# Sixteen-head attention in one block: weights loaded by the layer ahead, two units' outputs in one transpose, root tables fetched early

### What does this kernel compute?

```python
x = x + attn_b(layernorm(x), ...)

def attn_b(x, q_w, k_w, v_w, q_b, k_b, v_b, out_w, out_b):      # B, S, D = 2, 512, 256; 16 heads of 16
    q = heads(x @ q_w.T + q_b); k = heads(x @ k_w.T + k_b); v = heads(x @ v_w.T + v_b)
    q = apply_rope(q); k = apply_rope(k)
    probs = softmax(q @ k.T * 16 ** -0.5)
    out = merge_heads(probs @ v)
    return out @ out_w.T + out_b
```

### What was edited?

C becomes one block. Its four weight matrices, the two q and k biases and `turn_m` move into a class `FullWeights` that is made before B; B's SyncE issues their transfers behind the last head's weights. `layer_norm` goes; its steps stand at the start of C's block, in two halves: the first half is turned and copied, two parts are projected, then the second half is turned; ScalarE copies the second half ahead of the third bias. `brope` comes in two transfers, the broadcast biases on a semaphore of their own. ScalarE runs a root on one column into a spare tile (`fetch_root_table`) as its last instruction in B and in C. Two units of a sequence share one `o_pair`: the even one scales into 16 of each 32 columns, the odd one into the other 16, and only then the transpose runs; `oT` and `wout` have two groups instead of four. The memset of `c_o_even` goes.

```diff
+def fetch_root_table(k, warm):
+    k.nc.scalar.activation(warm[:], k.eye[:, 0:1], ACT.Sqrt)
...
-    w = np.zeros((BH, 32, D), np.float32)
-    w[:, :BD] = np.asarray(a["b_out_w"]).T.reshape(BH, BD, D)
-    a["b_out_w"] = w.reshape(BT * P, D)
+    w = np.asarray(a["b_out_w"]).T.reshape(BT // 2, 2, 4, BD, D)
+    a["b_out_w"] = np.ascontiguousarray(w.transpose(0, 2, 1, 3, 4)).reshape(BT // 2 * P, D)
...
-def expert_block(k, rep, rows=None, stored=None):
+def expert_block(k, rep, rows=None, stored=None, ahead=None):
...
                 for head in range(HEADS, FH):
                     sp.wait_ge(v_made, (head - HEADS + 1) * B)
                     load(head)
+                if ahead is not None:
+                    ahead.load(sp)
...
                     hidden(n)
+                if ahead is not None:
+                    fetch_root_table(k, ahead.warm)
...
+class FullWeights:
+    def __init__(self, k):
+        sb, self.d = k.sb, k.d
+        self.turn = sb("turn_m", [P, P])
+        self.qk = [sb(f"c_w{n}", [P, DC, BT * P]) for n in "qk"]
+        self.v, self.out = sb("c_wv", [P, DC, D]), sb("c_wout", [P, BT // 2, D])
+        self.bqk = sb("c_bqk", [P, 2, BT])
+        self.warm = sb("warm", [P, 1])
+        self.landed = k.sem("c_in")
+    def load(self, sp):
...
-        layer_norm(k, k.x, nrm, True, loads=constants_and_weights, measured=1)
...
+            @block.sync
+            def _(sp):
+                for m in range(2):
+                    sp.dma_start(brope[:, 2 * m:2 * m + 2], d["c_brope"][:, 2 * m:2 * m + 2]).then_inc(rope_in[m], 16)
+                for dst, name in ((bv, "b_v_b"), (bout, "b_out_b")):
+                    sp.dma_start(dst[:], d[name].rearrange("(a n) -> a n", a=1).broadcast_to([P, D])).then_inc(bias_in, 16)
...
-                pe.wait_ge(c_in, 160)
+                def turn_norm(half):
+                    pe.wait_ge(n_tile, 4 * half + 4)
+                    for c in range(DC):
+                        for t in range(4):
+                            last = nc.tensor.transpose(k.bank[DC * half + c][:, t * P:(t + 1) * P],
+                                                       nrm[:, 4 * half + t, c * P:(c + 1) * P], k.eye[:])
+                        last.then_inc(n_turned, 1)
                 def project(i):
                     j, m, b = parts[i]
+                    pe.wait_ge(n_kept, DC * b + DC)
...
+                turn_norm(0)
+                pe.wait_ge(c_in, 112)
                 project(0)
                 for i in range(NPART):
                     if i + 1 < NPART:
                         project(i + 1)
+                    if i == 0:
+                        turn_norm(1)
...
-                    for j in range(BT):
+                    for j in range(BT // 2):
...
             def _(act):
-                act.wait_ge(c_in, 160)
+                act.wait_ge(n_var, 1)
+                nc.scalar.activation(k.rstd[:], k.rstd[:], ACT.Sqrt).then_inc(n_root, 1)
+                keep_norm(0)
+                act.wait_ge(c_in, 112)
                 for n in range(NPART):
+                    if n == 2:
+                        keep_norm(1)
...
+                fetch_root_table(k, weights.warm)
...
             def _(pool):
                 nc.gpsimd.memset(v[:], 0.0).then_inc(zeroed, 1)
                 for n in range(2):
                     nc.gpsimd.memset(spread[n][:], 0.0).then_inc(zeroed, 1)
-                nc.gpsimd.memset(o_even[:], 0.0).then_inc(zeroed, 1)
-                pool.wait_ge(c_in, 160)
...
+                    if n:
+                        dve.wait_ge(o_scaled, n)
+                    if n >= 2:
+                        dve.wait_ge(o_kept, n // 2)
                     nc.vector.transpose(o_rows[:], k.bank[7][:]).then_inc(o_turned, 1)
...
-                    dve.wait_ge(o_scaled, n + 1)
-                    nc.vector.transpose(oT[:, j, b * T:(b + 1) * T], o_even[:]).then_inc(o_kept, 1)
+                    if side:
+                        dve.wait_ge(o_scaled, n + 1)
+                        nc.vector.transpose(oT[:, j // 2, b * T:(b + 1) * T], o_pair[:]).then_inc(o_kept, 1)
```

More of the change, by code:

```diff
@@ L154, in measure @@
     nc.vector.bn_aggr(k.mean_var[:, t, :], k.stats[:, t, :]).then_inc(signal, 1)
[L157 to L225, removed]
@@ L2020, with full_attention @@
 FIRST_ROWS = {4 + 3 * r: r for r in range(CH)}
-def full_attention(k):
+class FullWeights:
[8 more added lines that the diff above has]
+    def load(self, sp):
+        d, landed = self.d, self.landed
+        for dst, src in ((self.qk[0], "b_q_w"), (self.qk[1], "b_k_w"), (self.v, "b_v_w"), (self.out, "b_out_w")):
+            sp.dma_start(dst[:], d[src].rearrange("(c p) n -> p c n", p=P)).then_inc(landed, 16)
+        for n, name in enumerate(("b_q_b", "b_k_b")):
+            sp.dma_start(self.bqk[:, n], d[name].rearrange("(j p) -> p j", p=P), allow_slow_non_contiguous=True).then_inc(landed, 16)
+        sp.dma_start(self.turn[:], d["c_turn"]).then_inc(landed, 16)
+def full_attention(k, weights):
     nc, d = k.nc, k.d
@@ L2030, in full_attention @@
         sem = k.sem
+        turn_m, wqk, wv, wout, bqk, c_in = weights.turn, weights.qk, weights.v, weights.out, weights.bqk, weights.landed
+        brope = sb("brope", [P, 4, T])
+        bv, bout = sb("c_bv", [P, D]), sb("c_bout", [P, D])
+        rope_in, bias_in = [sem(f"c_rope_in{m}") for m in range(2)], sem("c_bias_in")
         nrm = sb("c_nrm", [P, NT, D])
[L2032 to L2036 removed]
         qk = [sb(f"c_{n}T", [P, BT, B * T]) for n in "qk"]
         v = sb("c_v", [P, NT, BH, HEAD_ROWS])
[L2040 to L2053 removed]
+        oT = sb("c_oT", [P, BT // 2, B * T])
+        n_var, n_root, n_recip, n_tile, n_turned, n_kept = (sem(f"c_{n}") for n in ("var", "root", "recip", "tile", "nturned", "nkept"))
         flat = [sb(f"c_flat{n}", [P, T]) for n in range(3)]
@@ L2184, in _ @@
                     if t % CH == 0:
[L2185 removed]
+                        pe.wait_ge(o_kept, (t // CH + 1) * BT // 2)
                     if t >= 4:
                         pe.wait_ge(added, t - 3)
[L2188 to L2189 removed]
+                    for j in range(BT // 2):
+                        last = nc.tensor.matmul(k.bank[t % 4][:, 0:D], oT[:, j, t * P:(t + 1) * P], wout[:, j, :], start=(j == 0), stop=(j == BT // 2 - 1))
                     last.then_inc(done, 1)
@@ L2233, in maximum @@
                     nc.vector.tensor_reduce(out, four[:], AX.X, ALU.max, negate=True).then_inc(maxed, 1)
-                dve.wait_ge(c_in, 160)
-                dve.wait_ge(zeroed, 4)
+                dve.wait_ge(k.measured[1], 2 * NT)
+                nc.vector.tensor_scalar(k.rstd[:], k.mean_var[:, :, 1], EPS, None, ALU.add).then_inc(n_var, 1)
+                dve.wait_ge(n_root, 1)
+                nc.vector.reciprocal(k.rstd[:], k.rstd[:]).then_inc(n_recip, 1)
+                dve.wait_ge(n_recip, 1)
+                for t in range(NT):
+                    nc.vector.tensor_scalar(nrm[:, t, :], k.x[:, t, :], k.mean_var[:, t, 0:1], k.rstd[:, t:t + 1],
+                                            ALU.subtract, ALU.mult).then_inc(n_tile, 1)
+                dve.wait_ge(zeroed, 3)
                 for n in range(NPART):
                     j, m, b = parts[n]
+                    if n < 2:
+                        dve.wait_ge(rope_in[m], 16)
                     dve.wait_ge(c_turned, n + 1)
@@ L2311, in build @@
             k.free_sems(kept)
+        weights = FullWeights(k)
         if "B" in layers:
-            expert_block(k, 0)
+            expert_block(k, 0, ahead=weights)
         if "C" in layers:
-            full_attention(k)
+            full_attention(k, weights)
         if "D" in layers:
```

44 lines of the change are left out of this document (13 added, 31 removed).

### What did one profiled run look like?

The page is one execution under the profiler, slowest core; times in us unless marked ns, Lnnn a source line. Parts: engine busy times, 40 slices in busy tenths (PEclk is TensorE's granted clock), DMA queues, the critical chain, the costliest instruction groups (busy, mean ns, idle before and its releaser), DMA issues. The chain is left out here.

```text
span 2559.8 us, 49049 instructions
## 1 busy us (share of the span) xinstructions
PE 2321.4 (91%) x18400; PEld 1610.1 (63%) x18400; DVE 1680.6 (66%) x3286; ACT 1194.9 (47%) x2936; POOL 1096.8 (43%) x1267
## 2 busy tenths in 40 slices
PE   7888898888988889888769999999899989999999
PEld 4577655776557865677646666676443456666685
DVE  7677686776867768678647777732367567777613
ACT  5644465554655546554434555422125445555411
POOL 0477534774347743477525544420130035444300
PEclk9999999999999999999989999998899999999999
DMA  2100001000010000000031000000100040000000
GB/s 64 37 2 3 2 17 38 2 2 2 18 38 2 2 2 17 17 2 2 2 96 34 19 20 19 1 1 1 51 1 1 1 123 19 15 18 13 1 1 17
DMA packets 57640, 46.29 MB, mean 18 GB/s; under 512 B 11576, under 2 KB 50880, under 8 KB 57024
## 3 DMA queue, kind: packets, MB, share of 16 engines
q1 hardware_dynamic: 57408, 43.16, 5.8%
HBM read 42.10 MB, written 1.05 MB: 17 GB/s over the span
## 5 line engine op out<-in xcount | busy, mean ns | idle before, releaser
L1265 DVE SCALAR_TENSOR_TENSOR work<-four,taps,work 128x511 f32<-128x511 f32 (+2 forms) x384 | 284.1, 747 | 78.7 <-ACT work L912 69.5
L1883 POOL TENSOR_TENSOR rot<-q_plain,ropes 128x512 f32<-128x512 f32 x64 | 81.0, 1265 | 534.6 <-ACT q_plain L1914 534.6
L624 PE MATMUL four<-xT,wring 128*128 128x512 f32 x512 | 254.5, 625 | 0.2 <-DVE work L1265 0.2
L979 ACT ACTIVATE work<-four 128x512 f32<-128x512 f32 x216 | 129.0, 597 | 267.5 <-PE four L734 241.1
L785 PE MATMUL four<-work 128*128 128x128 f32 x1536 | 215.6, 284 | 0.0
L1927 ACT ACTIVATE pr<-four,nmaxf 128x512 f32<-128x512 f32 (+3 forms) x256 | 134.0, 525 | 170.8 <-DVE nmaxf L1769 170.8
L1769 DVE TENSOR_REDUCE nmaxf<-four 128x1 f32<-128x512 f32 (+3 forms) x256 | 125.8, 491 | 125.7 <-PE four L1612 121.7
L785 PEld LDWEIGHTS four<-work 128*128 128x128 f32 x1536 | 191.9, 195 | 3.9
L1610 PE MATMUL four<-rot,rot 128*128 128x512 f32 (+3 forms) x512 | 178.7, 445 | 5.1 <-DVE rot L1761 3.5
L1190 POOL TENSOR_TENSOR work<-work 128x256 f32<-128x256 f32 x184 | 139.9, 761 | 100.0 <-PE bank L819 90.3
L1183 POOL TENSOR_TENSOR work<-work 128x256 f32<-128x256 f32 x184 | 146.0, 793 | 78.7 <-DVE work L1341 55.8
(11 more groups left out here) (283 smaller groups left out, 5417.4 us busy)
## 6 DMA issues: line engine op xcount, KB each, us to landing
wqkv<-in_f_wq_dram SPq DMA_DIRECT2D x32, 128.0 KB, 2.2
wqkv<-in_f_wk_dram SPq DMA_DIRECT2D x32, 128.0 KB, 2.4
wqkv<-in_f_wv_dram SPq DMA_DIRECT2D x32, 128.0 KB, 2.3
wo<-in_f_wo_dram SPq DMA_DIRECT2D x2, 2048.0 KB, 11.8
we<-in_f_we_dram SPq DMA_DIRECT2D x4, 1024.0 KB
wring<-in_Wk_dram SPq DMA_DIRECT2D x4, 512.0 KB, 3.8
wring<-in_Ww_dram SPq DMA_DIRECT2D x4, 512.0 KB, 5.6
wring<-in_Wv_dram SPq DMA_DIRECT2D x4, 512.0 KB, 3.7
```

Source lines behind the costliest of these rows:

```text
L624: last = nc.tensor.matmul(unit_bank(i)[:], wring[n % 2][:, c, h * P:(h + 1) * P], k.xT[:, c, b * T:(b + 1) * T], start=(c == 0), stop=(c = ...
L1265: ins = nc.vector.scalar_tensor_tensor(out=cbuf[i % 4][:, n:], in0=unit_bank(i)[:, 0:T - n], scalar=taps[:, {"q": 0, "k": 1}.get(kind, 2), ...
```

### How long did it take before?

| | us |
|---|---|
| runs | 2564.32, 2562.69, 2555.74 (median 2562.69) |
| profiled execution, time | 2561.54 |
| profiled execution, span | 2559.8 |
| PE busy in the span | 2321.4 (91%) |
| DVE busy | 1680.6 (66%) |
| ACT busy | 1194.9 (47%) |
| POOL busy | 1096.8 (43%) |
| mean granted clock of TensorE, share of full | 0.971 |

### What was expected?

Of C, the first 14.4 us had DMA engines 78% busy and TensorE waiting for transfers, the last 15.2 us TensorE busy 14.10. Gains 4.9 + 0.6 + 4.4 + 0.95 = 10.85 us off 2561.54 gave 2550.7 us, range 2545 to 2556.

### What happened to the run time?

About level: a run takes 0.48% less time than it did.

The changed kernel takes 2547.9 us (median of ten runs, 2539.64 to 2553.21) beside 2561.26 us for the kernel before (ten runs, 2553.43 to 2564.56). The ratio is 0.9952, with a 95% interval of 0.994 to 0.9964: 9 to 15 us less. The forecast was 2550.7 us, in a range of 2545 to 2556. The profiled execution took 2541.01 us, its span is 2539.2 us.

The account below looks back on a forecast made before the run.

Parts of the forecast that it names:

- Entry, up to the first projection: C's start: no table load ahead of the root, memset holds the norm, first projection 4.59 us behind the root's start.
- the case the prediction named with "about 3.6": C's entry: the memset already holds VectorE's first instruction at 1828.40, making the norm about 3.6 us later.
- Rival 1: C's entry: the memsets don't hold the norm, gain 8.4 instead of 4.9 us, 2547.2 us in all; chance 0.25.
- Entry, projection to rotation: C's entry: eight projection matmuls and eight turns take 7.0 us, between 6.67 in D and 7.45 in B.
- What the early weights did: C's start: seven of ten transfers move into B, so nothing waits for them; the remaining `brope` costs nothing.
- Root tables: Starts of C and D: root table fetched while ScalarE is idle, gaining 1.04 us at C and 0.95 at D.
- the sum of 4.9: C's entry: first rotation matmul 4.9 us earlier, that is 8.4 us without the hold, less 3.5 for the memset.
- Rival 2: Starts of C and D: the table is loaded again at each block, costing 1.04 + 0.95, 2552.7 us; chance 0.06.
- Units: C's eight units: one transpose fewer in three units whose successor waits, gain 0.6 us, bounds 0 to 1.0.
- Output stage: C's end: half the matmuls, VectorE then sets the end at 1.06 us a tile, gain 4.4 us, bounds 3.9 to 4.8.
- Rival 3, the lower clock: C's entry: the lower clock lasts longer, costing 3 to 5 us, 2554 to 2556 us; chance 0.13.

Follow-up runs that it names:

- e2: The changed kernel with GpSimd's three memsets waiting until the norm's last tile is written: C's entry 11.58 us, ratio 0.9932 to the kernel before.
- e5: The changed kernel with the memset of `c_v` done twice in a row: C's entry 18.43 us, one run.
- e8: The changed kernel with memsets behind the norm and 20 unread transposes at the head of TensorE's work in C: entry 8.79 us, ratio 0.9945 to the kernel before.
- e6: The changed kernel with the seven transfers of weights, biases and `turn_m` issued at C's start instead of in B: entry 15.08 us, one run.
- e12: The kernel before with only the order of C's ten transfers and their waits changed, all still issued at C's start: entry 11.30 us, ratio 0.9976.
- e11: The kernel before with the two early fetches of the root's table alone: C's entry 20.62 us, D's first scores 16.29 us, one run.
- e3: The kernel before with the packed outputs alone: output stage 10.21 us, units 130.94 us, ratio 0.9977.
- e9: The changed kernel with memsets behind the norm and unread transposes at the heads of B, C and D and behind C's last output matmul: ratio 0.9927.

### Why was the prediction right, and where its terms were off?

- *Entry, up to the first projection.* Worked out: no load ahead of the root, the first VectorE instruction held by the memset, then 4.59 us as in D; that is 8.6 us behind B's end. Measured 8.65. It was the first instruction that was held, the case the prediction named with "about 3.6"; 3.5 was taken, and e2 shows 3.4. Rival 1 (no hold, 2547.2 us) is refuted by e2 and e5, however near the median is to its number.
- *Entry, projection to rotation.* Mis-sized: 7.0 us taken, 1835.73 - 1829.42 = 6.31 measured. The order is not the reason, as TensorE had no idle time in that piece in B and D either. It is the clock: with the clock up throughout, e8 needs 4.38 us for the same matmuls; in the changed kernel the granted clock is 0.50 for the first 3.9 us of the piece (0.55 from 1832.42 to 1833.42), in D before for 4.6 us and in B for 6.2, and half of that on top gives 6.3, 6.7 and 7.5 us. So the 0.6 us by which the entry gained more are the clock's; without the hold (e2) the entry gains 8.9 us instead of 8.4.
- *What the early weights did.* The prediction took the loss at C's entry away because seven transfers leave C's start. e6 shows 0.1 us for the early issue, and e12 the loss undone with every transfer still late. The cost was the one wait for all ten transfers, with 1 MB of `brope` ahead of `turn_m`. The number came out because the change also split that wait, which the prediction had only as `brope` being read later; so this part was right by luck as to its cause.
- *Root tables.* Right at D in the root (0.98 us earlier), 0.85 instead of 0.95 us by the first scores. At C e11 shows none of the 1.04 us, as the projection waits for the transfers. In the changed kernel the hold covers it as well: before, the load ran beside the first `tensor_scalar`, and begun at 1821.05 it would have ended at 1822.33, while the held `tensor_scalar`, which the root needs, ended at 1824.59. So the sum of 4.9 was right, but its 1.04 us were not the table's; this is read from the rows, and no run takes the fetch at C out of the changed kernel. Rival 2, a second load, did not come.
- *Units.* Mis-sized: 0.6 taken, 0.41 measured; the unit with the shorter `normalise` went from 16.26 to 16.12 us, so one transpose is 0.14, and three of them 0.42.
- *Output stage.* Mis-sized: VectorE is the bound, as worked out, but at 0.98 us a tile instead of 1.06. The row from B has a `scalar_tensor_tensor` of 0.47 us where C has a `tensor_tensor` of 0.39 (0.38 in the earlier trace rows): 8 x 0.08 = 0.6 us, which is 5.01 instead of 4.4.
- *Rival 3, the lower clock.* It lasted no longer at the entry, but 3.9 us, less than in B and D. The 1.08 us of the value stage is the clock, and no term of the prediction: behind the same 3.2 us of idle time the same 24 value matmuls took 8.22 us before, 7.13 after, 8.39 in e3 and 5.45 in e11. Whether the change has a part in it stays open: the nine profiles built on the changed kernel show 55.58 to 55.83 us for that stretch, the five built on the kernel before 54.13 to 57.08.

The four stretches that answer to the terms gained 5.54 + 0.41 + 5.01 + 0.85 = 11.8 us, where 10.85 were forecast; the medians differ by 13.4.

### What carries over to other kernels?

Before a load is moved a layer ahead, look at which transfers the first reader really needs: a wait split in the order of use gave 9.2 us at C's entry in one profile, 2.7 of them by the clock; the early issue by itself gave 0.1 with the memset in the way and 3.3 without. When two blocks are merged, list what each engine now starts at the same moment, as a fill on GpSimd that nobody needs yet can hold VectorE's first instruction for its whole length. And cost an instruction by a row of its own kind: the add with and without the third operand differ by 0.08 us, and that times eight was the miss at the output.

### What did the runs show of the hardware?

The granted clock is a cost with a chance of its own. Ahead of C's norm TensorE is idle for 4 us or more, and the clock fell there in every profile that left that stretch empty; filling it with transposes kept it up at C and at D, not at B. Behind 3.2 us in the value stage it fell in most profiles and not in e11 and e12; in the last unit it fell in e8, e9 and e11 only (19.5 us from its shift to the output stage, elsewhere 17.9). Such a fall costs 1.6 to 2.9 us, which is as much as many edits here. In A and B, with the same computation, the profiles lie up to 19 us apart (B's end at 1812.03 to 1831.20); how much of that is the clock no run here shows. What decides whether a short gap lowers the clock stays open.

One memset held a VectorE instruction on eight elements a partition, normally 0.17 us, for 3.50 us, though it reads nothing, while the `reciprocal` of the same tile passed beside a second such memset in 0.20 us (e5).
